# First attention layer: whole banks of scores with the mask added by TensorE, and values computed as 32-column tiles

## The diff under test

The scores come by key/value head: 4 blocks of four heads for the first tile of queries and 8 blocks of two heads for the second. The weights are laid out anew on the host, so that k fills one 128-channel tile and each k/v head has a 32-channel slot for values. TensorE first writes the mask into the bank (identity times mask in fp32r) and adds the scores of two heads with each matmul; the queries carry the scale. VectorE takes the maxima of the bank in one instruction. ScalarE's exponentials read PSUM and accumulate no sums. The values (and a matrix of ones, for the row sums) are the stationary operand of 32 columns, with the probabilities moving; each head of the k/v head writes a 32-partition slice of PSUM. The result is already transposed, so the transposes of the heads go, and the output projection has four matmuls instead of two. Three banks hold scores instead of two, and one warming matmul is gone. VectorE copies mask and identity to fp32r and scales the queries ahead of its first four weight splits.

```diff
-UNITS = ([(0, i, [2 * i, 2 * i + 1, HEADS_PER_BLOCK + 2 * i, HEADS_PER_BLOCK + 2 * i + 1]) for i in range(PAIRS)]
...
+BLOCKS = [(0, g, None) for g in range(KVA)] + [(1, g, t) for g in range(KVA) for t in range(2)]
+UNIT_OF = [n if n < KVA else KVA + (n - KVA) // 2 for n in range(NU)]
+NS_A = 3
...
+                def exp_block(n):
+                    act.wait_ge(neg_a, n + 1)
+                    if n >= NPROBS_A:
+                        act.wait_ge(pt_psum_a, n - NPROBS_A + 1)
+                    keys_n = P * (BLOCKS[n][0] + 1)
+                    for i in range(4 * P // keys_n):
+                        seg = slice(i * keys_n, (i + 1) * keys_n)
+                        ins = act.activation(probs_a[:, n % NPROBS_A, seg], s_bank_a[n % NS_A][:, seg], ACT.Exp,
+                                             bias=neg_max_a[:, n % NPROBS_A, i:i + 1])
+                    ins.then_inc(exp_a, 1)
...
-                    for m in range(len(heads)):
-                        dve.tensor_tensor_reduce(probs_a[:, i, m * n:m * n + n], s_bank[u % 2][:, m * n:m * n + n],
-                                                 mask_a[:, keys(tile)], 1.0, MASKED, ALU.add, ALU.max,
-                                                 row_max_a[:, i, m:m + 1]).then_inc(masked_a, 1)
...
+                    dve.tensor_reduce(neg_max_a[:, n % NPROBS_A, 0:heads],
+                                      s_bank_a[n % NS_A][:, :].rearrange("p (h n) -> p h n", h=heads), AX.X, ALU.max,
+                                      negate=True).then_inc(neg_a, 1)
+
+                def unit_out(k):
+
+                    tile, g = k // KVA, k % KVA
+                    dve.wait_ge(pv_a, LAST_OF_UNIT[k] + 1)
+                    dve.reciprocal(inv_rows_a[:, k % 2, :], oa_bank[k % 2][:, P:2 * P]).then_inc(inv_a, 1)
+                    dve.wait_ge(inv_a, k + 1)
+                    dve.tensor_tensor(ot_a[:, tile, g, :], oa_bank[k % 2][:, 0:P], inv_rows_a[:, k % 2, :], ALU.mult)\
+                       .then_inc(ot_done_a, 1)
...
+                dve.memset(ones_a, 1.0).then_inc(ones_done_a, 1)
+                dve.wait_ge(masks_in, 16)
+                dve.tensor_copy(mask_r, mask_a).then_inc(mask_done_a, 1)
+                dve.wait_ge(ident_in, 16)
+                dve.tensor_copy(ident_r, ident).then_inc(mask_done_a, 1)
+                for t in range(2):
+                    dve.wait_ge(q_proj_a, t + 1)
+                    dve.tensor_scalar(q_a[:, t, :], q_bank_a[t][:, 0:T], SCALE_A, None, ALU.mult).then_inc(q_done_a, 1)
                 for c in range(SPLIT_BEFORE):
                     split_high(c)
-                for t in range(TT):
-                    dve.wait_ge(q_proj_a, t + 1)
-                    dve.tensor_copy(q_a[:, t, :], q_bank_a[t][:, 0:T]).then_inc(q_done_a, 1)
...
+                    if n >= NS_A:
+                        pe.wait_ge(exp_a, n - NS_A + 1)
+                    bank, heads = s_bank_a[n % NS_A], 4 * P // keys_n
+                    pe.matmul(bank[:, :], ident_r, mask_r[:, keys(tile)].unsqueeze(1).broadcast_to([P, heads, keys_n]),
+                              start=True, stop=False, skip_group_check=True)
+                    for i, t in enumerate((0, 1) if only is None else (only,)):
+                        at = i * 2 * keys_n
+                        ins = pe.matmul(bank[:, at:at + 2 * keys_n], q_a[r, t, tokens(tile)], k_a[r, :, 0:keys_n],
+                                        start=False, stop=True, skip_group_check=True)
                     ins.then_inc(scores_a, 1)
...
+                    for what in range(2):
                         for kt in range(tile + 1):
-                            ins = pe.matmul(oa_bank[u % 2][:, m * NV:(m + 1) * NV],
-                                            pt_a[:, u % 2, (m * (tile + 1) + kt) * P:(m * (tile + 1) + kt + 1) * P],
-                                            v_a[:, kt, g * HSA:g * HSA + NV], start=(kt == 0), stop=(kt == tile),
-                                            skip_group_check=True)
+                            for i, h in enumerate(heads):
+                                at = (i * (tile + 1) + kt) * P
+                                ins = pe.matmul(oa_bank[k % 2][h * ROW_TILE:(h + 1) * ROW_TILE, what * P:(what + 1) * P],
+                                                ones_a if what else v_a[:, kt, g * ROW_TILE:(g + 1) * ROW_TILE],
+                                                pt_a[:, n % 2, at:at + P], start=(what == 0 and kt == 0), stop=(kt == tile),
+                                                skip_group_check=True)
                     ins.then_inc(pv_a, 1)
...
-                    for k in range(KC):
-                        ins = pe.matmul(v_bank[:, 0:C], ot_a[:, tile, k, :], wo_a[:, k, :], start=(k == 0),
-                                        stop=(k == KC - 1), skip_group_check=True)
+                    for g in range(KVA):
+                        ins = pe.matmul(v_bank[:, 0:C], ot_a[:, tile, g, :], wo_a[:, g, :], start=(g == 0),
+                                        stop=(g == KVA - 1), skip_group_check=True)
                     ins.then_inc(y_a, 1)
...
-                project_v_a(0)
-                score_unit(0)
-                score_unit(1)
-                project_v_a(1)
+                score_block(0)
+                score_block(1)
                 for u in range(NU + 2):
                     if 2 <= u + 1 < NU:
-                        score_unit(u + 1)
-                    if u == 1:
-                        keep_warm(v_bank, 1)
+                        score_block(u + 1)
                     if 0 <= u - 1 < NU:
-                        transpose_unit(u - 1)
+                        transpose_block(u - 1)
                     if 0 <= u - 2 < NU:
-                        weigh_unit(u - 2)
-                    if u == OT_AT:
-                        transpose_heads(0)
-                    if u == OT_AT + 1:
+                        weigh_block(u - 2)
+                    if u == OUT_AT:
                         project_out_a(0)
                     if u == X1T_AT:
                         transpose_x1(0)
-                transpose_heads(1)
                 project_out_a(1)
```

More of the change, by code:

```diff
@@ L37 @@
 SCALE_A, SCALE_B = HSA ** -0.5, HSB ** -0.5
+ROW_TILE = 32
 WCH = 512
@@ L62 @@
 MASKS_A, NMASKS_A = layout(("mask_a", 3 * P), ("parity", 2))
-NV = 128
-VW = (KVA - 1) * HSA + NV
-W_A, NW_A = layout(("wk", KC * C), ("wq", KC * C), ("wv", KC * VW))
+VW = KVA * ROW_TILE
+W_A, NW_A = layout(("wk", KC * P), ("wq", KC * C), ("wv", KC * VW))
 COLS, NCOLS = layout(("bq", H), ("bk", H), ("bv", H), ("ln1_w", KC), ("ln1_b", KC), ("ln2_w", KC), ("ln2_b", KC),
@@ L74 @@
 NPROBS_A, NPROBS_B = 3, 4
-ARENA_A, NARENA_A = layout(("w_a", NW_A), ("xt", KC * T), ("q", TT * T), ("k", TT * 2 * T), ("pt", 2 * 4 * P),
-                           ("o", TT * C), ("ot", TT * KC * P), ("masks", NMASKS_A), ("w_out", KC * C),
-                           ("v", TT * VW))
+ARENA_A, NARENA_A = layout(("w_a", NW_A), ("xt", KC * T), ("q", 2 * T), ("k", 2 * T), ("pt", 2 * 4 * P),
+                           ("ot", TT * KVA * P), ("masks", NMASKS_A), ("w_out", KVA * C), ("v", TT * VW),
+                           ("inv", 2 * P), ("ones", ROW_TILE))
 ARENA_B, NARENA_B = layout(("w_up", E * KC * C), ("w_down", E * KC * C), ("units", E * KC * P),
                            ("probs", NPROBS_B * T), ("route", 6 * E), ("above", E * E), ("equal", E * E))
-UNITS = ([(0, i, [2 * i, 2 * i + 1, HEADS_PER_BLOCK + 2 * i, HEADS_PER_BLOCK + 2 * i + 1]) for i in range(PAIRS)]
[L83 to L87, removed]
+BLOCKS = [(0, g, None) for g in range(KVA)] + [(1, g, t) for g in range(KVA) for t in range(2)]
+NU = len(BLOCKS)
+UNIT_OF = [n if n < KVA else KVA + (n - KVA) // 2 for n in range(NU)]
+LAST_OF_UNIT = [max(n for n in range(NU) if UNIT_OF[n] == k) for k in range(TT * KVA)]
+NS_A = 3
 JOBS = [(tile, h) for tile in range(TT) for h in range(H)]
@@ L201, in build @@
                             for n in ("wk", "wq", "wv"))
-        q_a = in_arena(ARENA_A, "q", "p (t n) -> p t n", t=TT)
-        k_a = in_arena(ARENA_A, "k", "p (t h n) -> p t h n", t=TT, h=2)
+        q_a = in_arena(ARENA_A, "q", "p (t n) -> p t n", t=2)
+        k_a = in_arena(ARENA_A, "k", "p (h n) -> p h n", h=2)
         pt_a = in_arena(ARENA_A, "pt", "p (i n) -> p i n", i=2)
-        o_a = in_arena(ARENA_A, "o", "p (t n) -> p t n", t=TT)
-        ot_a = in_arena(ARENA_A, "ot", "p (t k n) -> p t k n", t=TT, k=KC)
+        ot_a = in_arena(ARENA_A, "ot", "p (t k n) -> p t k n", t=TT, k=KVA)
+        inv_rows_a = in_arena(ARENA_A, "inv", "p (i n) -> p i n", i=2)
+        ones_a = in_arena(ARENA_A, "ones")
         masks_a = in_arena(ARENA_A, "masks")
         mask_a = masks_a[:, MASKS_A["mask_a"][0]:MASKS_A["mask_a"][1]]
-        wo_a = in_arena(ARENA_A, "w_out", "p (k n) -> p k n", k=KC)
+        wo_a = in_arena(ARENA_A, "w_out", "p (k n) -> p k n", k=KVA)
         v_a = in_arena(ARENA_A, "v", "p (t n) -> p t n", t=TT)
```

(158 more changed lines are left out.)

14 lines of the change are left out of this document (3 added, 11 removed).

## The program it belongs to

```python
# attention A: 16 query heads of 16 channels, 4 key/value heads, window 128, 4 sink tokens
q, k, v = x @ Wq.T, x @ Wk.T, x @ Wv.T        # four query heads share one k and v head
att = einsum('bkgqd,bkjd->bkgqj', q, k) / sqrt(16)
att = softmax(where(mask, att, -inf))
y = einsum('bkgqj,bkjd->bkgqd', att, v)
x = layernorm(x + y @ Wo.T)
# block B: 16 heads of 128 with rotary embedding, biases, causal softmax,
# then a mixture of 4 experts (top 2), residuals and a last layernorm
```

## The kernel as it stood

| what | value |
|---|---|
| measured time, median of 3 runs | 178.13 us (177.98 to 180.47) |
| span of the profiled execution, slowest core (core 4) | 177.0 us |
| spans of the 8 cores in it | 170.1 to 177.0 us |
| busy share of the span: TensorE, its weight loads, VectorE, ScalarE, GpSimd | 86%, 71%, 69%, 55%, 48% |
| first score matmul of attention A | at 15.1 us, after 3.73 us of idle TensorE |
| first matmul of block B's value projection | at about 62.4 us |

### Profiler output for the unedited kernel

One profiled execution on the slowest core, in us unless ns is written; L12 is line 12 of the kernel. 1 busy time (PEld: TensorE's weight loads), 2 busy tenths in 40 slices (PEclk: granted clock), 3 DMA queues, 4 the chain that ended last, 5 costly groups with the idle time before them and its releaser, 6 DMA issues.

```text
span 177.0 us, 3182 instructions; the slowest of 8 cores (170.1 to 177.0 us)
## 1 busy us (share of the span) xinstructions
PE 152.0 (86%) x912; PEld 126.2 (71%) x912; DVE 122.8 (69%) x459; ACT 97.6 (55%) x316; POOL 85.5 (48%) x94
## 2 busy tenths in 40 slices
PE   6655999999958899988798699886999999999970
PEld 2345778787847678977687588565788899778950
DVE  1056733777997383299986999997579845668874
ACT  3020663655544335548595686767776755669620
POOL 0047640777464150099999787887245322301000
PEclk9997556999995799999999999997899999999999
DMA  5857982356444341655447554410991000000010
GB/s 124 218 173 167 242 256 47 79 162 163 130 106 111 86 84 36 132 109 119 110 108 158 118 110 115 94 30 13 276 311 43 0 0 2 4 0 0 4 31 30
DMA packets 9329, 18.13 MB, mean 102 GB/s; under 512 B 1376, under 2 KB 2144, under 8 KB 9056
## 3 DMA queue, kind: packets, MB, share of 16 engines
q1 hardware_dynamic: 8880, 17.40, 39.3%
q10 hardware_dynamic: 432, 0.53, 1.3%
HBM read 13.46 MB, written 0.26 MB: 78 GB/s over the span
## 4 chain that ended last, share of the span: by engine, by line
PE 53%; DVE 17%; issue 8%; POOL 5%; ACT 4%; DMA 4%; SPq 1%; DVEq 0%; ACTq 0%
PE s_bank L927 7%; DVE qk_ring L689 6%; PE s_bank L1020 4%; DMA qk_ring<-qk_ring 4%; PE y_bank L953 3%; PE o_bank L953 3%; PE t_bank L1028 3%; PE o_bank L1047 3%; PE y_bank L1047 3%; POOL rot L422 3%; PE y_bank L938 2%; PE v_bank L1092 2%; PE y_bank L1113 2%; PE qk_bank L1092 2%; PE y_bank L105 2%
## 5 line engine op out<-in xcount | busy, mean ns | idle before, releaser
L398 POOL TENSOR_TENSOR w_lo<-stage,w_hi 128x512 fp32r<-128x512 f32 x24 | 30.6, 1282 | 33.3 <-DVE w_hi L616 29.4
L687 DVE TENSOR_TENSOR qk_ring<-qk_ring,consts 128x512 f32<-128x512 f32 x16 | 20.2, 1265 | 7.7 <-DMA qk_ring<-qk_ring 7.7
L466 ACT ACTIVATE arena<-arena,rows_a 128x128 f32<-128x128 f32 (+1 forms) x32 | 14.2, 445 | 13.0 <-DVE rows_a L634 13.0
L412 POOL TENSOR_TENSOR arena<-arena,rows_b 128x256 f32<-128x256 f32 x16 | 9.8, 613 | 20.0 <-DVE rows_b L710 20.0
L927 PE MATMUL s_bank<-arena 32*128 32x128 f32 (+1 forms) x64 | 16.1, 411 | 3.7 <-DVE arena L825 3.7
L421 POOL TENSOR_TENSOR q_rot<-qk_ring 128x128 f32<-128x128 f32 x16 | 10.5, 657 | 16.0 <-DVE qk_ring L689 16.0
L503 ACT ACTIVATE arena<-arena,rows_b 128x128 f32<-128x128 f32 (+1 forms) x32 | 14.6, 457 | 6.5 <-DVE rows_b L704 6.3
L689 DVE TENSOR_TENSOR qk_ring<-qk_ring,consts 128x512 f32<-128x512 f32 x16 | 17.9, 1117 | 0.0
L422 POOL TENSOR_TENSOR rot<-qk_ring 128x384 f32<-128x384 f32 x16 | 17.8, 1114 | 0.0
L616 DVE CAST w_hi<-stage 128x512 fp32r<-128x512 f32 x22 | 11.2, 515 | 9.4 <-DMA stage<-w_b_dram 9.4
L405 POOL TENSOR_TENSOR w_lo<-stage,w_hi 128x256 fp32r<-128x256 f32 x16 | 16.6, 1040 | 0.4 <-ACT w_hi L458 0.4
(11 more groups left out here) (196 smaller groups left out, 444.2 us busy)
## 6 DMA issues: line engine op xcount, KB each, us to landing
stage<-w_b_dram SPq DMA_DIRECT2D x32, 256.0 KB, 3.2
qk_ring<-qk_ring SPq DMA_DIRECT2D x32, 128.0 KB, 2.3
arena<-w_moe_dram SPq DMA_DIRECT2D x2, 1024.0 KB, 10.5
qk_ring<-rows_dram SPq DMA_DIRECT2D x1, 704.0 KB, 5.7
consts<-consts_dram SPq DMA_DIRECT2D x1, 456.0 KB, 6.3
arena<-w_a_dram SPq DMA_DIRECT2D x1, 432.0 KB, 7.6
arena<-w_a_dram ACTq DMA_DIRECT2D x1, 256.0 KB, 4.0
arena<-xt_dram SPq DMA_DIRECT2D x1, 256.0 KB, 4.8
```

The costliest lines, as they stand in the source:

```text
L398: pool.tensor_tensor(w_lo[:, region(c)], stage[c % NSTAGE][:, :], w_hi[:, region(c)].bitcast(F32), ALU.subtract).then_inc(w_lo_done, 1)
L466: ins = act.activation(seg, seg, ACT.Exp, bias=neg_max_a[:, u % NPROBS_A, i:i + 1], scale=SCALE_A, accum_out=row_sum_a[:, u % NPROBS_A, i: ...
L687: dve.tensor_tensor(halves(qk_swap[i][:, :]), halves(qk_swap[i][:, :]), sin, ALU.mult)\
```

## Expected

The prediction took TensorE to set the pace from 15 to 62 us. Its terms, -1.4 - 2 - 4 + 5, gave -2.4 us; with about 2 us more from idle time at the start it forecast 173.5 us, range 167 to 180.

## Measured

Slower: a run takes 4.5% more time than it did.

The changed kernel takes 186.55 us (median of 4, 186.21 to 192.94) against 178.43 us for the kernel before: a ratio of 1.0449, 95% interval 1.0412 to 1.0487. The forecast was 173.5 us, range 167 to 180. It is 8.1 us slower, and the time lies outside the range.

What follows compares the result with a forecast made beforehand.

Steps and rivals of the forecast that it cites:

- filling the 3.73 us of idle time ahead of the scores: Before the first scores: the value projection fills most of TensorE's idle time, so the clock should hold better.
- The 4 us: Forecast gain on TensorE's two slow stretches, 20 to 30 and 50 to 60 us, from a better clock.
- 8 us that full clock was said to give: Gain counted for full clock in the slow stretches, 20 to 30 and 50 to 60 us; 4 us of it was forecast.
- VectorE gets one reduction a bank, so the stall should shrink: VectorE: one reduction a bank instead of a pass a head should shrink the stall from 50 us; no separate size.
- The step's length at full clock: Second-tile step on TensorE, 2.54 us before: some 0.4 us longer, or 5 us over twelve.
- The mask pass: Added to each TensorE step: one 512-column pass writing the mask, 0.23 us.
- half of them overlapping: Sixteen value passes, 1.78 us one after another, were to take about 1.0 us because half overlap.
- The transposes and the copy that go pay for the doubled projection: At the output projection: dropping the heads' transposes and copy was to offset its doubled matmuls, with no net cost.
- The start: Before the first scores: 1.40 us of weight splits and a 2.00 us warming matmul leave the path.
- the weight splits: Four weight splits that hold up the queries, removed from the path before the scores: 1.40 us gained.
- the 2 us of the warming matmul: Removing the warming matmul from TensorE's path was to gain 2.00 us.

## Afterwards

### Why the prediction was wrong

**The main cause: the values and row sums as 32-column matmuls kept TensorE at its half clock through half of the layer.** From 30 to 40 us TensorE was never idle, before and after, yet the granted clock (the part of full speed that it was allowed) was 1.00 before, on seven cores of eight, and 0.50 after, on every core; that is the lower of its levels, 1.2 instead of 2.4 GHz. A step took 4.78 us there and 3.06 us at full clock later on, so the five steps between 17 and 43 us lost 1.7 us each, some 8.6 us. With the same passes widened to 128 columns, and their number and order kept, all cores were at 1.00 from 30 us and the kernel took 183.33 instead of 186.55 us (at most 183.82, against at least 186.21), although its steps were 0.60 us longer at full clock (3.66 us). With the value product as before it took 181.72 us. The narrow matmuls did not bring the clock down here: it fell at about 16 us, ahead of the first of them at 20.7 us, as it did before the change. Nor did they lower it once it was back: from 46 to 58 us the same matmuls ran at 1.00 on seven cores and 0.98 on one. What they did is to keep it from coming back. The kernel before also ran slow, from about 16 to 29 us, so the net loss is smaller than 8.6 us; the experiment that undoes the value product puts the whole of that product, clock and passes, at 4.8 us.

The prediction took the opposite: that filling the 3.73 us of idle time ahead of the scores would let the clock hold, for a gain of 4 us. This is the step that failed. The idle time did go (0.44 us remained), and the clock fell to 0.50 from about 16 us all the same. With the warming matmul (one that computes nothing needed) put back, TensorE did not idle on the slowest core from 12 to 50 us, and the clock was still 0.50 from 20 to 40 us and the time 186.42 us. Idle time was not what held it down. The 4 us were half of 8 us that full clock was said to give, and those were counted too high: they took the stretch from 50 to 60 us whole, in which TensorE was busy for 7.41 us. The Trainium skill ("TensorE: Matmul & The Clock Gate", Part 1) says that the clock is set by how busy the engine has been; by the profile's busy share this trace disagrees, as ten fully busy microseconds read 0.50. Why narrow matmuls keep the clock low stays open: the scores use 32 rows of the array in both kernels, and the two were not separated.

**The second cause, which the prediction did not have: an order of work on VectorE.** The change sets the residual of the first tile one step earlier, and with it the split of that tile's layernorm output into a high and a low part, which now stood ahead of the last normalisation. TensorE waited 3.75 us for that. The output projection behind the wait ran at half clock and took 3.22 us to the next matmul. With the split put behind the normalisation the kernel took 182.21 us, 4.3 us less. With both causes undone it took 178.35 us against 179.15 us for the kernel before (ratio 0.9897, interval 0.9758 to 1.0035): the two account for the net loss. What is left of the change gains nothing that this interval would show. It starts the scores 4.2 us earlier, but with the value product as before a step still took 2.76 us instead of 2.54.

**"VectorE gets one reduction a bank, so the stall should shrink": wrong.** The prediction expected the wait of TensorE from 50 us to shrink. The reduction takes 0.60 us to VectorE's next instruction, little less than the two passes of 0.34 that it replaces in the second tile. And the inverse of the row sums grew from 0.16 us on 128x2 or 128x4 to 0.95 us on 128x128, and there are eight of them. VectorE was 99% busy from 50 to 60 us (68% before). TensorE's waits were 0.39 and 1.67 us, then the 3.75 us, where they had been 1.78 and 0.81 us, then 0.35 and 0.47. The Trainium skill ("VectorE: DVE Perf Modes", "First, the fixed hardware budget") says that a reciprocal is an iterative divide with a repeat count of 8. The trace agrees in direction: with a copy in its place the instruction took 0.28 us. What the reciprocals cost the kernel stays open (185.48 us without them, with runs from 182.59 to 190.94).

**The step's length at full clock: about right, in part by a wrong route.** Forecast was 0.4 us more a step, 5 us over twelve; at full clock it was 0.52 more (3.06 against 2.54), 6 us. The mask pass took 0.42 us to the next matmul instead of 0.23; with the value product as before it took 0.41, so the 32-column passes are not the reason. The sixteen value passes took 1.00 us, as forecast, but not by half of them overlapping: they took 1.01 us at half clock too (31.48 to 32.49 us). At 63 ns each they keep the pace of something other than the array's clock. They do overlap: widened to 128 columns the same sixteen took 1.70 us at full clock and 3.28 at half, and at half clock a float32 pass of 512 columns of the scores took 1.00 us, 0.25 for 128. The Trainium skill ("TensorE: Matmul & The Clock Gate", Part 3) says that matmuls on different column tiles run at the same time, and these times agree.

**"The transposes and the copy that go pay for the doubled projection": short by some half a microsecond.** With four matmuls instead of two the first tile's projection took 1.75 us, its clock rising on the way, and the second tile's 1.62 us where it ran at full clock; in the kernel before, transposes and projection took 0.22 and 0.87 us of TensorE's time.

**The start: right.** The scores began at 10.9 instead of 15.1 us, 4.2 us earlier, where 3.4 were counted in two terms, the weight splits and the warming matmul. But the 2 us of the warming matmul were not gained at the end: put back, it left the time at 186.42 us. And with the narrow matmuls gone and the order of the split restored, the earlier start left the kernel level with the one before.

### What to carry to other kernels

A busy TensorE is not a TensorE at full clock: after a change in the shape of matmuls read the granted clock of each stretch, on all cores, before adding up durations. A stretch at full clock does not show that the same matmuls would bring the clock back from half: here they held it and did not restore it. Narrow tiles that save time can cost more than they save when the stretch around them then runs at half clock; here sixteen passes of 32 columns beat sixteen of 128 by 0.70 us a step and still lost 3.2 us. And when a stage is moved by a step, look at what else is counted from it, and what then stands ahead of the last operation that the next stage waits for.

### What was not expected of the hardware

- Matmuls of 128x32 stationary took the same time at both clock levels: sixteen of 128 moving float32 columns in 1.00 us at 1.00 and 1.01 us at 0.50.
- The half clock lasted for 16 us of uninterrupted work (26.7 to 42.9 us) and ended during a projection with full 128x128 operands. The same matmuls then held 1.00 from 46 to 58 us on seven cores of eight (0.98 on the other).
- Two casts of 128x128 took 2.31 us where they lay beside GpSimd's work (GpSimd had a run of three subtractions from 61.8 to 65.5 us), and 0.69 us in the run where they came later.
